# First two score blocks moved ahead of the fifth piece's maxima, with small moves at both ends

**Profiler page.** How to read it: one execution, slowest core, us unless ns; L and a number is a source line. 1 busy time by engine, 2 the same in 40 slices (tenths; PEclk the granted TensorE clock), 3 DMA queues, 4 the chain that set the end, 5 groups by cost and what they waited for, 6 DMA issues and landing times.

```text
span 563.7 us, 10945 instructions; the slowest of 8 cores (560.1 to 563.7 us)
## 1 busy us (share of the span) xinstructions
PE 548.5 (97%) x4009; PEld 439.9 (78%) x4009; DVE 414.6 (74%) x534; ACT 388.8 (69%) x696; POOL 345.4 (61%) x273
## 2 busy tenths in 40 slices
PE   7899999999999999999999999999999999999997
PEld 6676888887787777888777877888877888787775
DVE  3888778888779777988778777888675656447663
ACT  4798687767676678767667677876666767675351
POOL 2549777767556777767556678766555566786000
PEclk9899999999999999999999999999999999999999
DMA  8530000200020010200020102000020340010000
GB/s 206 168 94 29 2 1 1 53 1 1 0 55 9 13 56 10 43 1 2 0 58 3 54 15 45 9 1 2 0 37 1 68 135 0 1 52 3 0 2 6
DMA packets 29956, 17.44 MB, mean 31 GB/s; under 512 B 19064, under 2 KB 27088, under 8 KB 29904
## 3 DMA queue, kind: packets, MB, share of 16 engines
q1 hardware_dynamic: 29504, 16.42, 11.4%
q10 hardware_dynamic: 400, 0.31, 0.3%
HBM read 14.50 MB, written 2.23 MB: 30 GB/s over the span
## 4 chain that ended last, share of the span: by engine, by line
PE 87%; DVE 6%; ACT 3%; DMA 2%; issue 1%; SPq 0%; DVEq 0%; ACTq 0%
PE ps L598 34%; PE ps L731 19%; PE ps L714 10%; PE ps L715 10%; PE ps L681 7%; DMA v<-ctx_T 2%; PE ps L747 1%; PE ps L769 1%; DVE wk_raw L1379 1%; ACT sa_p L1234 1%; PE ps L604 1%; PE ps L757 1%; ACT ctx_hi L1121 1%; DVE negmp L1307 0%; ACT prob L1068 0%
## 5 line engine op out<-in xcount | busy, mean ns | idle before, releaser
L562 POOL TENSOR_TENSOR acc<-acc,prob 128x512 f32<-128x512 f32 x216 | 289.8, 1341 | 92.8 <-ACT prob L1068 65.9
L1307 DVE TENSOR_REDUCE negmp<-ps 128x2 f32<-128x1024 f32 x128 | 150.9, 1221 | 94.4 <-PE ps L681 94.2
L1011 ACT ACTIVATE ks<-ps,bT 64x512 fp32r<-64x512 f32 x128 | 87.5, 684 | 117.2 <-PE ps L598 115.5
L1068 ACT ACTIVATE prob<-ps 128x512 f32<-128x512 f32 x256 | 135.4, 602 | 5.8 <-PE ps L715 5.1
L714 PE MATMUL ps<-q,ks 128*128 128x256 f32 x512 | 128.9, 287 | 0.6 <-ACT prob L1068 0.6
L715 PE MATMUL ps<-q,k 68*128 68x256 f32 x512 | 126.9, 283 | 0.0
L731 PE MATMUL ps<-prob,v 128*64 128x256 f32 x1024 | 118.1, 382 | 0.1
L1277 DVE SCALAR_TENSOR_TENSOR ks<-ps,bT,ks 64x512 fp32r<-64x512 f32 x128 | 95.9, 749 | 7.8 <-ACT ks L1011 5.6
L714 PEld LDWEIGHTS ps<-q,ks 128*128 128x128 f32 x512 | 97.9, 191 | 3.8 <-issue 2.2
L731 PEld LDWEIGHTS ps<-prob,v 128*64 128x64 f32 x1024 | 70.5, 137 | 37.2 <-ACT prob L1068 0.9
L715 PEld LDWEIGHTS ps<-q,k 68*128 68x128 f32 x512 | 98.0, 192 | 1.1
(11 more groups left out here) (193 smaller groups left out, 453.1 us busy)
## 6 DMA issues: line engine op xcount, KB each, us to landing
v<-ctx_T SPq DMA_DIRECT2D x6, 512.0 KB, 11.0
wq_raw<-L_xattn_Wq SPq DMA_DIRECT2D x4, 256.0 KB, 4.2
wv_raw<-L_xattn_Wv SPq DMA_DIRECT2D x4, 256.0 KB, 4.2
ff_w<-ctx_T SPq DMA_DIRECT2D x2, 512.0 KB, 12.4
wo<-L_xattn_Wo SPq DMA_DIRECT2D x8, 128.0 KB, 2.3
wk_raw<-L_xattn_Wk SPq DMA_DIRECT2D x3, 256.0 KB, 3.2
gate_rounded<-ff_w SPq DMA_DIRECT2D x22, 32.0 KB, 1.7
up_rounded<-ff_w SPq DMA_DIRECT2D x22, 32.0 KB, 1.7
```

The lines of the kernel that those rows point to most:

```text
L562: pool.tensor_tensor(acc[:, u % 2, :], before, prob[:, b % PRING, :], ALU.add).then_inc(acc_ok, 1)
L1011: act.activation(ks[heads[h], g % KRING, h, :], bank_of("k", g)[heads[h], :], ACT.Identity, bias=bkT[heads[h], j:j + 1]).then_inc(khi_ok, 1)
L1068: act.activation(prob[:, b % PRING, :], bank_S(b), ACT.Exp).then_inc(exp_ok, 1)
L1307: dve.tensor_reduce(negmp[:, slot_q(pair_of(u)), :, qt, at], maxima_banks[qt], AX.X, ALU.max, negate=True)\
```

**Timings so far.**

- time, median of 3 (lowest to highest): 562.75 us (562.29 to 564.53)
- the profiled execution's own time / its span: 565.39 / 563.7 us (core 6)
- spans of the eight cores: 560.1 to 563.7 us, granted clock 0.994 to 1.000
- TensorE matmul busy: 548.5 us (97%)
- VectorE, ScalarE, GpSimd busy: 414.6 (74%), 388.8 (69%), 345.4 us (61%)
- chain that ended last: TensorE 87%, VectorE 6%, ScalarE 3%, DMA 2%

**Reference program.**

```python
def xattn(Q, K, V):                       # Q: layernorm(x) [256, 256], K = V = ctx [4096, 256]
    q = scale * (Q @ Wq + bq); k = K @ Wk + bk; v = V @ Wv + bv     # 16 heads of 64
    a = softmax(einsum('nlhd,nshd->nhls', q, k))
    return einsum('nhls,nshd->nlhd', a, v).reshape(...) @ Wo + bo
x = x + xattn(layernorm(x), ctx, ctx)
x = x + self_attn(layernorm(x))           # scores * exp(-0.01 |i - j|), latent keys and values
h = silu(fp4_linear(layernorm(x), w_gate)) * fp4_linear(layernorm(x), w_up)
x = x + fp4_linear(h, w_down)
```

**Change tried.** Six moves. TensorE: `scores(0)` and `scores(1)` now stand ahead of the maxima of piece 4 (the fifth). VectorE: `k_low(2)` (the third piece) now stands behind those maxima's reduction; `q_second(0)` comes two pieces later; the first weight rounding's five operations are shared out over steps 1 and 3. ScalarE: `wv_high(0)` comes before `k_high(0)`. In the tail the copy `pT3` goes from ScalarE to VectorE.

```diff
         def round_ops(n):
             c = n // ROUND_EVERY
+            if n in (1, 3):
+                return [(0, op) for op in ((0, 1, 2) if n == 1 else (3, 4))]
...
-                   "pT1", "rl", "rw", "ow", ...
+                   "pT1", "rl", "rw", "pT3", "ow", ...
...
-        turned_at = lambda i: (t_v, v_at[f"pT{i}"]) if i < 2 else (t_a, a_at[f"pT{i}"])
+        turned_at = lambda i: (t_a, a_at["pT2"]) if i == 2 else (t_v, v_at[f"pT{i}"])
...
                 if n == 0:
+                    scores(0)
+                    scores(1)
                     maxima(PPC, 0)
                     maxima(PPC, 1)
-                    scores(0)
-                    scores(1)
...
+            pe.wait_ge(*turned_at(2))
             pe.wait_ge(*turned_at(3))
             rows_out(1).then_inc(t_p, 1)
...
             context_high(1)
+            wv_high(0)
             act.wait_ge(bias_ok, 1)
             k_high(0)
             q_first(0, (0, 1), (1, 0))
             q_out(0)
-            wv_high(0)
             context_high(2)
...
-            for i in range(2, 4):
-                act.wait_ge(t_p, p_at[f"pT{i}"])
-                done(act.activation(pT[:, i % 2, ...], ps[:, pT_bank[i], :], ACT.Copy), f"pT{i}")
+            act.wait_ge(t_p, p_at["pT2"])
+            done(act.activation(pT[:, 0, 4:8, :]..., ps[:, pT_bank[2], :], ACT.Copy), "pT2")
...
                 if g < 2:
                     k_low(g)
-                if g == 0:
+                if g == 2:
                     q_second(0)
             unit_max(0)
             rows(0)
             k_low(3)
-            k_low(2)
             maximum(PPC, 0)
             maximum(PPC, 1)
+            k_low(2)
             k_low(PPC)
...
+            dve.wait_ge(t_p, p_at["pT3"])
+            done(dve.tensor_copy(pT[:, 1, 4:8, :]..., ps[:, pT_bank[3], :]), "pT3")
             dve.wait_ge(t_p, p_at["o"])
```

More of the change, by code:

```diff
@@ L392, in perceiver_core @@
         V_STEPS = ["ln", "ln1", "ln2", "ln3", "rstd", "xn2_0", "xn2", "s0", "n0", "s1", "n1", "s2", "n2", "s3", "n3", "pT0",
-                   "pT1", "rl", "rw", "ow", "so", "ln4", "ln5", "rstd3", "xn3_0", "xn3"] + x_ops + ["h"] + h_ops + ["res"]
+                   "pT1", "rl", "rw", "pT3", "ow", "so", "ln4", "ln5", "rstd3", "xn3_0", "xn3"] + x_ops + ["h"] + h_ops + ["res"]
         v_at = {name: i + 1 for i, name in enumerate(V_STEPS)}
-        A_STEPS = ["sd2"] + [f"p{i}" for i in range(H // 2)] + ["pT2", "pT3", "sd3", "x1s", "eg"]
+        A_STEPS = ["sd2"] + [f"p{i}" for i in range(H // 2)] + ["pT2", "sd3", "x1s", "eg"]
         a_at = {name: i + 1 for i, name in enumerate(A_STEPS)}
         P_STEPS = [f"s{i}" for i in range(4)] + [f"pT{i}" for i in range(4)] + ["o", "gate", "up"]
-        turned_at = lambda i: (t_v, v_at[f"pT{i}"]) if i < 2 else (t_a, a_at[f"pT{i}"])
+        turned_at = lambda i: (t_a, a_at["pT2"]) if i == 2 else (t_v, v_at[f"pT{i}"])
         p_at = {name: i + 1 for i, name in enumerate(P_STEPS)}
@@ L1235, in _ @@
                                     accum_out=s_l[:, i:i + 1]), f"p{i}")
-            for i in range(2, 4):
-                act.wait_ge(t_p, p_at[f"pT{i}"])
-                done(act.activation(pT[:, i % 2, i // 2 * 4:i // 2 * 4 + 4, :].rearrange("p a b -> p (a b)"),
-                                    ps[:, pT_bank[i], :], ACT.Copy), f"pT{i}")
+            act.wait_ge(t_p, p_at["pT2"])
+            done(act.activation(pT[:, 0, 4:8, :].rearrange("p a b -> p (a b)"), ps[:, pT_bank[2], :], ACT.Copy), "pT2")
             copy_out("rT", rT[:, :], bank_of("t", "rT")[:, 0:D])
@@ L1634, in _ @@
                                    half_of[:, :].unsqueeze(1).unsqueeze(3).to_broadcast(shape), ALU.mult), "rw")
+            dve.wait_ge(t_p, p_at["pT3"])
+            done(dve.tensor_copy(pT[:, 1, 4:8, :].rearrange("p a b -> p (a b)"), ps[:, pT_bank[3], :]), "pT3")
             dve.wait_ge(t_p, p_at["o"])
```

**Outcome.** New time over old: 1.0145, so slower.

The changed kernel takes 571.96 us (median of 6 runs, 570.09 to 574.29); beside it the kernel before took 564.54 us (median of 6). The ratio is 1.0145, 95% interval 1.0118 to 1.0172: slower by about 8 us, and above the range that was forecast. In some executions the cores of one die show a lower granted clock and the kernel takes some per cent longer; such executions are left out of all medians and ratios here.

A forecast was written before the change was run, and what follows sets the result against it. TensorE was taken to bound the kernel nearly everywhere (97% busy), with gaps only in the first 57 us and the tail. About 1.9 us of lag less 1.08 us taken back summed to about +0.8 us: 563.5 us, range 560.5 to 567.0.

The forecast's parts named there:

- The early value weights bring everything forward by 1.1 us: First value projection, at 21.77 us after 1.11 us idle: weights converted ahead of the keys bring all behind about 1.1 us earlier.
- The residual, taken off VectorE's early queue, helps VectorE to keep up: Early VectorE queue: moving the first query's residual later helps VectorE keep up with the earlier work; no size of its own.
- The sixth key projection waits for the third piece's low parts, through their shared bank, and ScalarE's queue takes up a part of the lag: Near 41.8 us: projection starts some 2.8 us later; keys' copy and second pair of exponentials follow only about 1.9 us late.
- The idle stretch might lower TensorE's clock: Slow-side risk: over 3 us of new TensorE idle might lower its clock, as a 2.36 us gap did; slower by over 0.5%: 0.22.
- The lighter rounding takes back 1.08 us near 56 us: Projection at 56.25 us: two rounding passes leave VectorE before it, so most of its 1.08 us idle time goes.
- The moved eviction in the tail is worth 0 to 0.2 us: Tail: the moved eviction runs beside matmuls that don't wait for it, worth zero to 0.2 us.

**Why the prediction was wrong.**

The main cause of the 1.45% is two new waits near the start, each made by a VectorE operation put later in its queue, with TensorE at half clock behind both. The larger is that of the third piece's low parts (`k_low(2)`), which free the PSUM bank of the sixth key projection: with these late and the residual in its old place, the kernel is at 1.0097 of the one before, with neither late at 0.9987; the difference is 1.1%, about 6 us. The smaller is that of the first query's residual (`q_second(0)`), which ScalarE waits for: with it late and the low parts in their old place 1.0068, so 0.8%, about 4.6 us. The intervals of 1.0097 and 1.0068 overlap; the traces tell which is larger. From the first to the eighth piece's maxima TensorE took 39.6 us (median of eight cores) with neither late, 42.7 with the residual late (42.0 to 44.1) and 45.6 with the low parts late (44.9 to 46.7). With both late it took 47.6, and the ratio is 1.0145: each alone is a loss, and together they cost 8.0 us of this stretch, less than the sum of 3.1 and 6.1. The loss stays to the end: on the profiled cores the eighth piece's maxima start 6.31 us later than before (59.77 to 66.08), and the span is 6.2 us longer.

The prediction had 563.5 us, +0.8 us. Step by step:

- *The early value weights bring everything forward by 1.1 us.* Held. From the first to the third piece's maxima TensorE took 8.87 us before (18.31 to 27.18) and 7.65 us after (17.32 to 24.97): 1.2 us.
- *The residual, taken off VectorE's early queue, helps VectorE to keep up.* This step failed. It looked at the queue that the operation left and not at who waits for its result. ScalarE's first copy of the second query waits for all six query operations of the pair before, and the fourth piece's keys stand behind that copy. ScalarE waited 2.93 us, TensorE 2.65 us, at a place for which the sum had no term; TensorE's clock fell there too. The help to VectorE was real but small: with both operations early, six of eight cores took 5.26 to 5.28 us from the third to the fourth piece's maxima, against 4.57 before, so 0.7 of the 1.2 us gained is lost there when the residual stays early. The Trainium skill, page "PSUM — Partial Sum Buffer", section "Engine vs sequencer instructions", says that the queues of ScalarE, VectorE and GpSimd are strict FIFO; the trace agrees: the keys' copy, whose projection had been done, follows at 30.64 us, right behind the query copy of 29.65 us.
- *The sixth key projection waits for the third piece's low parts, through their shared bank, and ScalarE's queue takes up a part of the lag.* The wait held, the second half failed. With the residual in its old place the projection started 4.50 us after the fifth piece's maxima with the low parts late, and 0.66 us (38.96 to 39.62) with them early: 3.8 us. That is the forecast, 2.8 us later than before although all ahead of it came 1 us earlier. But 0.9 us was to vanish in ScalarE's queue, so that the keys' copy and the exponentials came 1.9 us late instead of 2.8, and hardly any did: with the wait filled and the clock full, the next maxima came 5.82 us behind the projection, and 5.99 us where there was no wait. How much of the wait comes of the scores standing ahead of the maxima (VectorE stood idle 1.82 us there) no run shows.
- *The idle stretch might lower TensorE's clock.* This was named, but left out of the sum. It came on all eight cores: granted clock 0.62 to 0.82 from 42 to 51 us. Key projection to next maxima took 8.35 us with the half clock and 5.82 with the wait filled and the clock full: 2.5 us on those two cores. In the changed kernel the stretch took 7.13 to 8.38 us by core, so it was less on some. The rest, 3.8 us, is the wait; together 6.3, which agrees with the 6 us of the ratio. The Trainium skill, page "TensorE: Matmul & The Clock Gate", section "What's actually happening", says that "the default state is throttled, and activity releases the throttle"; these traces agree: 2.07 us for the projection after 3.77 us of idle time, 1.20 us where it follows other work.
- *The lighter rounding takes back 1.08 us near 56 us.* Held: from the seventh to the eighth piece's maxima 6.93 us before, 5.60 after: 1.3 us.
- *The moved eviction in the tail is worth 0 to 0.2 us.* Held: from the last transposes of the self-attention's probabilities to the output projection 3.84 us before (540.48 to 544.32) and 3.85 after (546.77 to 550.62).

So the gains, 1.2 and 1.3 us, were there as forecast. Two terms of the losses were missing, the residual's wait and the clock, and one was some 0.7 us too small, the bank's, for the part that ScalarE's queue was to take up. Moving the scores ahead of the maxima did nothing that shows where both operations are early: 0.9987 with it, 0.9980 without, intervals overlapping.

How the clock's part adds up over the whole run is known from the intervals on single cores alone: the runs that filled the waits with matmuls were to price it at the end, and ran past the waits by 3.1 us (1.8 us where only one was filled), about what they saved.

Without the two late operations the moves give 1.9 us on cores with full clock (median 558.5 us against 560.4), but only 0.1 to 0.2% of the time. The slowest of eight cores sets it, and that one mostly has a clock under 1.000; that this hides the rest is not shown.

**What to carry to other kernels.**

Before moving an operation later in an in-order queue, list every semaphore that it raises and every wait that counts on it, also sums over several operations and "this buffer is free" signals. Then ask what stands behind each waiter in its own queue. A new idle stretch on a busy TensorE is to be priced as the wait and, as a second case, the wait plus a stretch at half clock behind it (here 3.8 and 6.3 us), and it is carried to the end in full where TensorE is the bound from there on.

**What was not expected of the hardware.**

- The shorter new wait, 2.65 us with another 0.76 us soon behind it, was followed by half clock too on the changed kernel's profiled core: the four key matmuls took 2.08 us instead of 1.20 (1.64 to 2.08 us over its eight cores). The stretch after the 3.76 us wait was as slow, 2.07 us.
- Each call of a 128x128 float32 identity matmul shows as two matmul rows: 20 calls gave x40 and 4.73 us, 18 gave x36 and 4.18 us, so 0.23 us a call, where 18 had been put into a wait of 2.65 us (0.15 us a call).
- A filler doesn't always hold the clock. With both waits filled, core 3's 40 filler matmuls took 6.36 us where core 0's took 4.73, behind the same 1.09 us of idle time: core 3 was granted 0.50 of the clock from 43 to 45 us, core 0 1.00.
